# A new, written-out order for the tasks of the first attention in a two-layer adaLN kernel

**Profile.** How to read it: one execution, slowest core, us unless ns; L and a number is a source line. 1 busy time by engine, 2 the same in 40 slices (tenths; PEclk the granted TensorE clock), 3 DMA queues, 4 the chain that set the end, 5 groups by cost and what they waited for, 6 DMA issues and landing times.

```text
span 217.8 us, 3136 instructions; the slowest of 8 cores (216.9 to 217.8 us)
## 1 busy us (share of the span) xinstructions
PE 200.0 (92%) x1065; PEld 124.9 (57%) x1065; DVE 156.8 (72%) x466; ACT 119.8 (55%) x233; POOL 78.0 (36%) x97
## 2 busy tenths in 40 slices
PE   7899799989989889999999999987989999999963
PEld 2445565556655437888777788543555446264542
DVE  0648876748874574779999886964998776649992
ACT  2574978485766735535577554026268666751440
POOL 8100492953227559349975582220000000101000
PEclk9999999999999999999999999999999999999999
DMA  4899820000000069108400000000000000000001
GB/s 111 171 248 285 265 93 0 0 0 3 0 3 3 0 108 186 49 3 96 144 3 0 0 3 0 3 0 0 0 0 3 0 0 0 5 0 0 0 12 36
DMA packets 7405, 9.98 MB, mean 46 GB/s; under 512 B 2447, under 2 KB 5487, under 8 KB 7262
## 3 DMA queue, kind: packets, MB, share of 16 engines
q1 hardware_dynamic: 6670, 9.01, 16.9%
q10 hardware_dynamic: 720, 0.79, 1.7%
HBM read 9.51 MB, written 0.28 MB: 45 GB/s over the span
## 4 chain that ended last, share of the span: by engine, by line
PE 65%; DVE 18%; ACT 10%; DMA 2%; issue 2%; POOL 1%; ACTq 0%; DVEq 0%
PE banks L892 16%; PE banks L564 9%; PE banks L583 8%; PE banks L546 6%; PE banks L922 5%; PE banks L528 4%; ACT a_pt L662 3%; PE banks L899 3%; PE banks L272 3%; DMA X<-in_x 2%; ACT head_keys L649 2%; PE banks L600 2%; DVE c_negmax L728 1%; PE banks L1912 1%; ACT head_keys L651 1%
## 5 line engine op out<-in xcount | busy, mean ns | idle before, releaser
L272 PE MATMUL banks<-zeros_bf 128*128 128x512 bf16 x152 | 40.5, 399 | 1.4 <-POOL zeros_bf L1702 1.4
L725 DVE CUSTOM_DVE_ANT_0 last_weights<-banks,mask 128x256 bf16<-128x256 f32 (+2 forms) x64 | 28.3, 488 | 10.0 <-PE banks L546 9.7
L564 PE MATMUL banks<-qs,head_keys 128*128 128x512 f32 (+2 forms) x96 | 31.7, 385 | 3.9 <-ACT a_pt L662 1.6
L546 PE MATMUL banks<-head_keys,qs 128*128 128x512 f32 (+2 forms) x96 | 33.9, 396 | 0.5 <-DVE c_negmax L728 0.2
L564 PEld LDWEIGHTS banks<-qs,head_keys 128*128 128x128 f32 x96 | 16.2, 188 | 17.9 <-ACT a_pt L662 7.4
L662 ACT ACTIVATE a_pt<-banks 128x384 f32<-128x384 f32 (+1 forms) x48 | 23.5, 532 | 4.8 <-PE banks L564 4.3
L272 PEld LDWEIGHTS banks<-zeros_bf 128*128 128x128 bf16 x152 | 15.0, 102 | 19.0 <-issue 6.4
L728 DVE TENSOR_REDUCE c_negmax<-banks 128x1 f32<-128x512 f32 x32 | 20.6, 685 | 5.4 <-PE banks L546 5.4
L1014 ACT ACTIVATE moe_hid<-banks 128x512 f32<-128x512 f32 (+1 forms) x24 | 14.3, 597 | 15.5 <-PE banks L892 15.4
L1683 POOL TENSOR_TENSOR w_low<-w_raw,w_high 128x704 fp32r<-128x704 f32 x8 | 13.4, 1702 | 24.0 <-DVE maxparts L739 16.7
L1097 DVE TENSOR_TENSOR moe_hid<-moe_hid,banks 128x512 f32<-128x512 f32 (+1 forms) x24 | 16.1, 676 | 7.5 <-ACT moe_hid L1014 7.5
(11 more groups left out here) (241 smaller groups left out, 371.4 us busy)
## 6 DMA issues: line engine op xcount, KB each, us to landing
w_raw<-in_W1T SPq DMA_DIRECT2D x2, 704.0 KB, 9.6
w_raw<-in_W2T SPq DMA_DIRECT2D x2, 704.0 KB, 12.6
w_raw<-in_W3T SPq DMA_DIRECT2D x2, 512.0 KB, 12.7
share_rows<-shares SPq DMA_DIRECT2D x1, 1024.0 KB, 9.9
wv_wide<-in_Wv SPq DMA_DIRECT2D x1, 512.0 KB, 6.5
bv_wide<-in_bv SPq DMA_DIRECT2D x1, 512.0 KB, 8.5
a_pt<-in_wmod ACTq DMA_DIRECT2D x1, 384.0 KB, 9.6
w_raw<-in_W3T SPq DMA_DIRECT2D x1, 384.0 KB, 15.8
```

The costliest lines, as they stand in the source:

```text
L272: self.nc.tensor.matmul(bank[:, 0:n], self.zeros[:, 0:P], self.zeros[:, 0:n], start=True, stop=True)
L546: last = nc.tensor.matmul(bank[:, c:c + att.keys(q)], qs[:, s, q * P:(q + 1) * P], self.head_keys(h)[:, 0:att.keys(q)], start=True, stop=True)
L564: last = nc.tensor.matmul(bank[:, c:c + S - first], self.head_keys(h)[:, kb * P:(kb + 1) * P], qs[:, s, first:S], start=True, stop=True)
L725: last = nc.vector.tensor_tensor_reduce(sums, bank[:, c:c + keys], sh["mask"][:, S - keys:S], 1.0, LOWEST, ALU.add, ALU.max, top)
```

**Starting point.**

| | us |
|---|---|
| median of 3 runs | 220.51 (219.77 to 235.75) |
| time of the profiled execution | 219.52 |
| its span, slowest core | 217.8 (cores 216.9 to 217.8) |
| PE / PEld busy | 200.0 (92%) / 124.9 (57%) |
| DVE busy | 156.8 (72%) |
| ACT busy | 119.8 (55%) |
| POOL busy | 78.0 (36%) |

**Computes.**

```python
h = _layernorm(x, axis=-1) * (1 + ca) + sa
qkv = h @ W_qkv + b_qkv                      # 16 heads, hd = 8
scores = jnp.einsum('bhqd,bhkd->bhqk', Q, K) / math.sqrt(hd)
scores = scores + slopes[:, None, None] * rel
scores = jnp.where(causal, scores, -jnp.inf)
attn = jax.nn.softmax(scores, axis=-1)
out = jnp.einsum('bhqk,bhkd->bqhd', attn, V).reshape(B, S, D)
x = x + ga * (out @ W_out + b_out)
```

**Patch.** The rules that built the two lists (`tasks`, `merge`, `second`, the tails, `between`) are removed, and both lists are written out as tables. No instruction's work is changed; only its place in the queues. In the table of the first attention scores often stand two by two; the `KE` of a round stand later and further apart, with `T` tasks between; `MP` and `M` stand further behind the scores they gather (`M` of round 2 comes after two scores and three `T` of the next round); the first `T` of a round stand further behind their `M`; `LOW`, `HIGH`, `MOD` and `W3` are spread over other places; in the end part one `T` and one `PV` stand between the last `M` and the first `T` that reads it, and `OT` of group 2 comes behind the last `T`. The table of the second attention is written out too, and cut below.

```diff
@@ -80,88 +80,6 @@
     def width(self, u):
         k, c = self.units[u][-1]
         return c + S - self.first_query(k)
-    def tasks(self, early, between):
-        order, behind, credit = list(early), [], 0.0
-        given, cost = 1.2, {"T": 1.0, "PV": 0.5 if self.causal else 0.8, "OT": 1.0}
-        def follow():
-            nonlocal credit
-            credit += given
-            while behind and credit >= cost[behind[0][0]]:
-                credit -= cost[behind[0][0]]
-                order.append(behind.pop(0))
-            credit = min(credit, given)
-        last = len(self.score_tiles) - 1
-        for s in range(self.tiles):
-            for n, tile in enumerate(self.score_tiles):
-                order.append(("S", s, *tile))
-                if n == 1 and s:
-                    order.append(("M", s - 1))
-                follow()
-                if n == 2 and s:
-                    behind = self.merge(behind, self.second(s - 1))
-                if n == 2 and s and s + 1 < self.tiles:
-                    order.append(("Q", s + 1))
-                if s and s + 1 < self.tiles:
-                    order += self.keys_made(s + 1, n - last // 2)
-                order += between.get((s, n), [])
-            order.append(("MP", s))
-        return (self.causal_tail if self.causal else self.full_tail)(order, behind)
...
-    def causal_tail(self, order, behind):
-        s, g, last = self.tiles - 1, self.groups - 1, len(self.units) - 1
-        turned = lambda u: [("T", s * self.per + i, u) for i in range(self.per)]
-        before = [task for task in behind if task[0] == "T"]
-        weigh = [task for task in behind if task[0] == "PV"]
-        assert len(before) + len(weigh) + 1 == len(behind) and len(weigh) == TB - 1
-        first, middle, final = (turned(u) for u in range(last + 1))
-        return order + [*before, ("M", s), *first, middle[0], weigh[0], *middle[1:3], weigh[1], middle[3], final[0], weigh[2],
-                final[1], ("OT", g - 1), *final[2:], *[("PV", g, k) for k in range(TB)],
-                *[("OT", g, *half) for half in self.halves(g)]]
-    def keys_made(self, s, step):
-        return [("K", s)] * (step == 0) + [("KE", s, step)] * (step in range(self.per))
-    def merge(self, behind, new):
-        n = max([0] + [n + 1 for n, x in enumerate(behind) if x[0] == "T"])
-        order, rest = behind[:n], behind[n:]
-        while rest:
-            order += new[:2] + rest[:1]
-            new, rest = new[2:], rest[1:]
-        return order + new
-    def second(self, s):
-        heads = range(s * self.per, (s + 1) * self.per)
-        g, full = heads[-1] // 4, heads[-1] % 4 == 3
-        order = []
-        for u in range(len(self.units) + 1):
-            if u < len(self.units):
-                order += [("T", h, u) for h in heads]
-            if u and full:
-                order += [("PV", g, k) for k, _ in self.units[u - 1]]
-        return order + [("OT", g, *half) for half in self.halves(g)] if full else order
 
     def halves(self, g):
 
@@ -1435,44 +1353,60 @@
 
 def adaln_two_layers(nc, i, out):
     L0, L1 = Attention("a", 16, True), Attention("c", 8, False)
-    turned = [("HT", 0), ("HT", 1)]
-    halves = [(kind, half) for kind in ("KB", "QB") for half in range(len(HALVES))]
-    first = lambda att: [("K", 0), ("KE", 0, 0), ("Q", 0)] + [("KE", 0, i) for i in range(1, att.per)]
-
-    between = {
-        (0, 2): [("MOD", 0)], (0, 3): [("Q", 1)], (0, 4): [("MOD", 1)], (0, 5): [("K", 1)],
-        (0, 7): [("MOD", 2)], (0, 11): [("MOD", 3)], (1, 3): [("V", 0)]}
-    for n in range(4):
-        between.setdefault((0, 6 + n), []).append(("KE", 1, n))
-    for e in range(EH):
-        between.setdefault((0, 9 + e) if e < 3 else (1, 0), []).append(("HIGH", e))
-        between.setdefault((1, 0), []).append(("LOW", e))
-    for at, pair in (((2, 0), 0), ((2, 3), 1), ((2, 6), 2)):
-        between.setdefault(at, []).append(("W3", pair))
-    a_tasks = L0.tasks([("MC", 0)] + turned + halves + first(L0), between)
-    at = a_tasks.index(("M", L0.tiles - 1)) + 1
-    a_tasks[at:at] = [("GATES", 0), ("WO", 0)]
-    a_tasks += [("P1", 0), ("P1", 1), ("P2", 0), ("P2", 1)]
-    c_tasks = L1.tasks(turned + halves + first(L1) + [("K", 1)],
-                       {(0, 1): [("KE", 1, 0), ("KE", 1, 1)], (0, 2): [("Q", 1)], (0, 4): [("V", 0)]})
-
...
+    a_tasks = [
+        ("MC", 0), ("HT", 0), ("HT", 1), ("KB", 0), ("KB", 1), ("QB", 0), ("QB", 1), ("K", 0), ("Q", 0),
+        ("KE", 0, 0), ("KE", 0, 1), ("S", 0, 0, 0), ("S", 0, 0, 1), ("KE", 0, 2), ("S", 0, 0, 2), ("KE", 0, 3),
+        ("Q", 1), ("S", 0, 0, 3), ("MOD", 0), ("LOW", 0), ("S", 0, 1, 0), ("MOD", 1), ("S", 0, 1, 1), ("S", 0, 1, 2),
+        ("HIGH", 0), ("KE", 1, 0), ("S", 0, 1, 3), ("K", 1), ("KE", 1, 1), ("LOW", 1), ("S", 0, 2, 0),
+        ("S", 0, 2, 1), ("KE", 1, 2), ("KE", 1, 3), ("S", 0, 2, 2), ("HIGH", 1), ("MOD", 2), ("S", 0, 2, 3),
+        ("LOW", 2), ("MP", 0), ("S", 1, 0, 0), ("HIGH", 2), ("S", 1, 0, 1), ("M", 0), ("S", 1, 0, 2), ("Q", 2),
+        ("T", 0, 0), ("HIGH", 3), ("S", 1, 0, 3), ("T", 1, 0), ("S", 1, 1, 0), ("V", 0), ("S", 1, 1, 1), ("LOW", 3),
+        ("T", 2, 0), ("MOD", 3), ("T", 3, 0), ("S", 1, 1, 2), ("K", 2), ("T", 0, 1), ("T", 1, 1), ("W3", 0),
+        ("S", 1, 1, 3), ("S", 1, 2, 0), ("S", 1, 2, 1), ("KE", 2, 0), ("T", 2, 1), ("KE", 2, 1), ("T", 3, 1),
+        ("PV", 0, 0), ("S", 1, 2, 2), ("S", 1, 2, 3), ("T", 0, 2), ("S", 2, 0, 0), ("MP", 1), ("T", 1, 2),
+        ("T", 2, 2), ("S", 2, 0, 1), ("T", 3, 2), ("PV", 0, 1), ("KE", 2, 2), ("M", 1), ("W3", 1), ("S", 2, 0, 2),
+        ("KE", 2, 3), ("PV", 0, 2), ("T", 4, 0), ("S", 2, 0, 3), ("S", 2, 1, 0), ("T", 5, 0), ("PV", 0, 3),
+        ("T", 6, 0), ("Q", 3), ("T", 7, 0), ("OT", 0), ("S", 2, 1, 1), ("T", 4, 1), ("KE", 3, 0), ("KE", 3, 1),
+        ("K", 3), ("S", 2, 1, 2), ("T", 5, 1), ("KE", 3, 2), ("S", 2, 1, 3), ("T", 6, 1), ("W3", 2), ("S", 2, 2, 0),
+        ("PV", 1, 0), ("S", 2, 2, 1), ("S", 2, 2, 2), ("T", 7, 1), ("S", 2, 2, 3), ("MP", 2), ("T", 4, 2),
+        ("S", 3, 0, 0), ("T", 5, 2), ("S", 3, 0, 1), ("T", 6, 2), ("KE", 3, 3), ("T", 7, 2), ("M", 2), ("PV", 1, 1),
+        ("S", 3, 0, 2), ("S", 3, 0, 3), ("T", 8, 0), ("T", 9, 0), ("S", 3, 1, 0), ("PV", 1, 2), ("S", 3, 1, 1),
+        ("PV", 1, 3), ("S", 3, 1, 2), ("S", 3, 1, 3), ("T", 10, 0), ("T", 11, 0), ("OT", 1), ("T", 8, 1),
+        ("S", 3, 2, 0), ("T", 9, 1), ("S", 3, 2, 1), ("T", 10, 1), ("S", 3, 2, 2), ("S", 3, 2, 3), ("T", 11, 1),
+        ("T", 8, 2), ("T", 9, 2), ("T", 10, 2), ("MP", 3), ("M", 3), ("T", 11, 2), ("PV", 2, 0), ("T", 12, 0),
+        ("GATES", 0), ("WO", 0), ("T", 13, 0), ("T", 14, 0), ("T", 15, 0), ("PV", 2, 1), ("T", 12, 1), ("T", 13, 1),
+        ("T", 14, 1), ("PV", 2, 2), ("PV", 2, 3), ("T", 15, 1), ("T", 12, 2), ("T", 13, 2), ("T", 14, 2),
+        ("T", 15, 2), ("OT", 2), ("PV", 3, 0), ("PV", 3, 1), ("PV", 3, 2), ("PV", 3, 3), ("OT", 3, 0), ("OT", 3, 1),
+        ("P1", 0), ("P1", 1), ("P2", 0), ("P2", 1)
+    ]
+
+    c_tasks = [
+        ("HT", 0), ("HT", 1), ("KB", 0), ("KB", 1), ("QB", 0), ("QB", 1), ("K", 0), ("KE", 0, 0), ("Q", 0),
+        ("KE", 0, 1), ("K", 1), ("S", 0, 0, 0), ("S", 0, 0, 1), ("KE", 1, 0), ("KE", 1, 1), ("S", 0, 1, 0), ("Q", 1),
...
```

More of the change, by code:

```diff
@@ L118, in full_tail @@
[L118 to L128, removed]
```

**Predicted.** TensorE was taken to bound the stage, so only its idle time could be won. Gains of 1.3, 0.6 and 0.4 us sum to 2.3 us, less 0.4 us: 1.9 us off, 218.5 us predicted, range 216.6 to 220.4 us.

**Outcome.** The edit cost 0.88% of the run time.

The kernel after has a median of 225.88 us (221.97 to 231.75, 4 runs) against 220.21 us (219.77 to 235.75, 4 runs) before. The comparison leaves out two executions of after (229.72 and 231.75 us, with cores 0 and 1 at mean clocks of 0.871 to 0.881) and the one of before at 235.75 us; the ratio of the others, 221.97 and 222.03 us on the side of after, is 1.0088 with an interval of 1.0045 to 1.0130. So the change made the kernel slower by 0.9%.

A forecast was written before the change was run, and what follows sets the result against it.

The forecast's parts named there:

- waits for exponentials and key copies: First attention, TensorE waiting on ScalarE: 2.6 us of waits, half of it won by key copies placed between exponentials, 1.3 us.
- the addition of the maxima: End part: VectorE's 0.70 us addition to the queries, covered by a T and a PV behind the last M, 0.6 us won.
- the output copy of group 2: Turn of group 2: the last T tasks no longer held behind this 0.49 us copy, perhaps 0.4 us won.
- new hiccups: Two T banks for three T in a row: new waits of 0.5 us each, giving back about 0.4 us.
- The total idle time of 4.7 us: TensorE's idle time, 3.35 us from 20 to 60 us plus 1.34 us from 60 to 70 us; the most winnable.
- the wait for key copies: First attention: TensorE waits once, 1.0 us, on a burst of key copies; the new table puts them between exponentials.
- The rival named: Late T tasks and key copies pile up before the last maxima; four more 0.5 us waits, 222.5 us; no own chance.

**Why the prediction was wrong.**

**Main cause.** The prediction was 218.5 us, 1.9 us faster; measured was 0.9% slower, near 222.0 us. The new order does speed the first attention up, by some 5 us on a core that nothing holds up, but it also puts ScalarE's first copy of expert weights ahead of the four key copies of round 1. In the profiled execution the load that this copy needs was there when ScalarE reached it at 19.12 us on one core, and landed only at 23.6 us on another. Where the load is late, ScalarE waits, the key copies behind it come late and TensorE runs out of scores; on the core with the latest load its clock then fell to half, and this core sets the time. With this copy alone put back behind the key copies the kernel took 215.35 us (ratio 0.978 to before); with this copy alone moved forward in the old order it took 226.35 us (ratio 1.026). So the place of one task costs about 3% and hides a gain of 2.2%.

**The step that failed: the list of what the change moves.** The prediction took `HIGH`, `LOW` and `MOD` as "spread over other places" and gave them no price. It priced what waits for a moved task, and not what a moved task itself waits for. In the trace of before no ScalarE copy of expert weights waited for its load: it started at 23.15 to 23.97 us, when the load had landed. That looked like a task without a wait, but other work had covered the load. With the new table ScalarE reaches the copy at 19.1 to 19.8 us. The eight cores of after show how the loss grows with the wait (first column: wait of ScalarE for the load; second: waits of TensorE for key copies; third: time from the first score to the turn, the transposing matmuls that end the first attention; fourth: span):

| core | load | key copies | first score to turn | span |
|---|---|---|---|---|
| 7 | 0 | 0 | 51.50 | 211.7 |
| 2 | 0 | 0 | 51.53 | 213.4 |
| 4 | 0.5 | 0.2 | 51.55 | 212.3 |
| 0 | 0.7 | 0.3 | 51.76 | 212.2 |
| 3 | 0.8 | 0.4 | 51.86 | 212.6 |
| 5 | 1.6 | 1.1 | 52.66 | 214.0 |
| 1 | 1.9 | 1.4 | 52.93 | 213.4 |
| 6 | 3.9 | 3.1 | 58.45 | 220.3 |

Up to 1.4 us of idle time a core loses about what it idles. Core 6 loses 6.95 us on core 7: 3.1 us of waits, and 3.9 us more in which TensorE is busy with the same 329 matmuls, 54.02 against 50.15 us. That is the price of the 10 us at half clock (core 6, from its first score to the turn; window: PE, PEld, DVE, ACT, POOL, granted clock, DMA share, GB/s):

```profile
15.53:73.97 58.44, 54.02 (x329) 33.72 (x329) 40.14 (x162) 38.58 (x77) 27.52 (x37) 0.91 0.23 65
```

A run with the new table and eight matmuls of zeros added ahead of the last scores of round 0 fits this: ScalarE still waited up to 2.8 us for the load, TensorE idled at most 0.6 us for the key copies, its clock stayed at 1.00 in this stretch, and the kernel took 216.92 us, 2.3% less than without them. One of its four executions still took 222.15 us.

The Trainium skill, "TensorE: Matmul & The Clock Gate", Part 1, says that the array's default state is throttled, 1.2 GHz, and that activity releases it to 2.4 GHz. The traces agree: core 6 shows 0.50 at the end of its 2.84 us of idle time, and 1.00 again from 36 us on, with TensorE at work.

**The gain was mis-sized.** The sum was 2.3 us less 0.4 us. The 1.9 us that were left, taken off the median of 220.51 us, give 218.6 us and not 218.5, which changes nothing. From the first score to the turn that ends the attention, core 7 took 56.46 us before and 51.50 us after, 4.96 us less. The idle time of TensorE in it fell from 5.48 to 1.35 us, its busy time from 50.98 to 50.15 us (before, then after, columns as above):

```profile
16.06:72.52 56.46, 50.98 (x329) 31.45 (x329) 39.48 (x162) 38.91 (x77) 27.25 (x38) 1.00 0.20 64
15.06:66.56 51.50, 50.15 (x329) 31.09 (x329) 39.88 (x162) 38.61 (x77) 27.45 (x37) 1.00 0.25 72
```

Term by term: the prediction took half of the 2.6 us of waits for exponentials and key copies, 1.3 us; 2.4 us went. For the addition of the maxima it took 0.6 us; 0.8 us went. For the output copy of group 2 it took 0.4 us; 0.5 us went there, and 0.3 us more at group 0, which it had not counted. The 0.4 us charged for new hiccups did not come: the waits for exponentials fell from five to one. And 0.8 us came from time that the profile counts as busy, which the prediction took as fixed. The total idle time of 4.7 us was near the gain of 4.96 us; no row shows why only 1.9 us of it should be won.

**One reason given was not the reason.** The prediction expected to win on the wait for key copies because the new table puts these copies between exponentials and no longer in bursts. That wait was of 0.96 us, before the first exponential. A modulation matmul (the task `MOD`) waited for a bank of PSUM that the burst of round 1's key copies still read. The new table runs these four copies in a burst too (first line before, second after, core 7):

```profile
24.13 0.91 PE L1912 MATMUL banks<-a_pt,csilu 128*128 128x384 f32 x2 [0.96 <-ACT head_keys L649]
20.20 2.42 ACT L567 ACTIVATE head_keys<-banks,a_hot 128x512 fp32r<-128x512 f32 x4 [0.29 <-PE banks L449]
```

In rounds 2 and 3 exponentials stood between the copies in the old list already. What did move is the last `MOD`: it stood two scores behind the copies and now stands well inside round 1. No run moved it alone, so that this ended the wait is likely and not shown; for this 1.0 us the prediction was right by luck.

**The rival named was not the one that came.** The prediction saw the other side in T tasks that pile up on ScalarE in the end part. On core 7 of after, TensorE is busier from 60 to 70 us than before, 9.04 us of 10 against 8.66 us. That the 222.5 us given for this rival lie near the measured 222 us is chance.

**What held.** TensorE bounds the stage, ScalarE and VectorE ended its waits, and what was won there reached the end whole: core 7 is at the turn 5.96 us earlier than before and ends 6.1 us earlier. Some 1 us of both lies ahead of the first score, which started at 15.06 us and not at 16.06; between the cores of one execution that start differs by 0.8 us before and 0.6 us after, so these traces do not show how much of it the new order won.

**What to carry to other kernels.**

When a change reorders the queue of an engine that works in order, list for every moved task what it waits for, loads above all, and compare the new time with the latest landing over all cores and executions. A task that shows no wait in the old trace may only be covered. On a program over several cores the slowest core counts, so a wait that hits one core in eight is paid in full, and where it starves TensorE for 2 to 3 us, as here, the clock may be lost on top (3.9 us on core 6).

**What the runs showed of the hardware.**

- In one execution the same load (W2T, 704 KB) let ScalarE start without a wait at 19.12 us on core 7 and only at 23.57 us on core 6.
- Idle stretches of TensorE of 2.84, 3.11, 2.24 and 2.09 us each brought a granted clock of 0.50, for about 10, 10, 7 and 3 us, while one of 2.27 us on another core did not.
- A second fall of the clock near 176 to 192 us, in a stage that the change does not touch and with TensorE busy for 2.00 of each 2 us, appears on some cores of after and of each of the three runs that moved this copy or added matmuls. On core 6 of after:

```profile
184.00:186.00 2.00, 2.00 (x9) 1.07 (x8) 1.82 (x6) 1.08 (x2) 0.00 (x0) 0.63 0.00 0
186.00:188.00 2.00, 2.00 (x5) 1.19 (x5) 1.54 (x9) 1.43 (x4) 0.73 (x1) 0.52 0.00 0
```

Cores 0 and 2 of after are alike up to there (turn at 67.12 us on both); core 2 had this fall and ended 1.2 us later, 213.4 against 212.2 us. In executions of the kernel before, cores with a mean clock of 0.988 to 0.992 also end about 1 to 2 us later than those at 1.000. So a loss of this size falls on both sides of the comparison, though the one kept trace of before shows no such fall. Its cause was not tried.
